# LSTM recurrence on one core: TensorE's loop body cut from 16 steps to 4, the projection 3 steps ahead, the split x in a ring of four steps

## The chip, the cores and the metric

The kernel runs on one core of a Trainium2 chip. The metric is the device time of one execution in microseconds (us). The engines are TensorE (PE, with its weight loads as PEld), VectorE (DVE), ScalarE (ACT), GpSimd (POOL) and SyncE (SP, which issues the DMAs). They run their own instruction streams and meet at semaphores alone.

## What is computed

A residual LSTM layer: 32 rows, 128 steps, width 512. `cond_1024` is the first hidden state.

```python
xW = jnp.einsum('ntd,dg->ntg', x, Wx) + b
def step(carry, xw_t):
    prev_h, prev_c = carry
    a = xw_t + prev_h @ Wh
    i = jax.nn.sigmoid(a[:, :Hdim])
    f = jax.nn.sigmoid(a[:, Hdim:2 * Hdim])
    o = jax.nn.sigmoid(a[:, 2 * Hdim:3 * Hdim])
    g = jnp.tanh(a[:, 3 * Hdim:])
    next_c = f * prev_c + i * g
    next_h = o * jnp.tanh(next_c)
    return ((next_h, next_c), next_h)
...
return x + hs
```

## The kernel before

**Numbers and layout.** Every float32 product is made of three float16 ones. An operand is scaled by a power of two and split into a high part (HI) and the rest (LO); the products are HI by HI, HI by LO and LO by HI. One step's hidden state, 32 rows by 512, lies on 128 partitions as four blocks of 32. A step has 48 matmuls of the hidden state against `wh_part` (L624, "recurrent") and 48 of x against `wx_part` (L616, "product"), each writing 32 partitions by 512 columns of the step's bank in `gates`.

**The four loops.** TensorE issues `recurrent(s)` and behind it the product of step s + 7 (`AHEAD`), so that it has work while the other engines turn the gates of step s into the next hidden state. ScalarE's step: three activations of the gates (`if_act` L326, `g_act` L328, `o_act` L330), the tanh of c (`tc` L333), then `seed`, which refills the bank just read with the scaled bias for step s + 8 (L315), and in two steps of each eight `x_hi`, which writes the high part of half a chunk (a chunk is 8 steps; L303). VectorE's step: `fc`, `ig`, `c`, then the high part of the new hidden state (L486) and its transpose `hT` (L490, semaphore `hT_hi_ready`), then h itself (L494), the low part (L499), its transpose (L503), and only behind these the work on x: the maximum of a coming chunk (`x_max_half`), its transpose (`x_turn_half`), its scale (`x_scales`) and `x_lo`, which writes the low part of half a chunk (L443, semaphore `x_lo_ready`). GpSimd adds the residual (L264) and reduces a maximum over partitions once per chunk (`x_top_of`). SyncE streams x in and the result out.

**What sets the order.** Each engine's order is written out by hand in its block and is the order in which it executes. `x_part` holds two whole chunks of the split x, so `x_lo` of a chunk runs in the steps r = 5 and 6 of the chunk two before it (`x_lo(i, k + 2, ...)`); TensorE's first wait for it, in `x_half`, stands behind the recurrent group four steps later. TensorE's program is 16 steps written out, a loop of 6 iterations with 16 steps each, and 16 more written out (`last_step`), in which the 9 products left are spread over 15 steps. A step is 96 matmuls and 96 weight loads.

The functions that the diff touches:

Of the kernel before, what the change touches and what calls it, by code (L numbers as in the profile page):

```python
# [11 lines left out]
P = 128  # L12
# [5 lines left out]
BANKS = 8  # L18
AHEAD = 7
# [11 lines left out]
def lstm_kernel(nc: bass.Bass, x: bass.AP, h0: bass.AP, wx: bass.AP, wh: bass.AP, bias: bass.AP,  # L31
# [8 lines left out]
    ROUND = BANKS // HALVES  # L40
    MH = M // HALVES
    HB = CH // 2
    NCH = T // CH
# [11 lines left out]
    with ctx:  # L55
# [37 lines left out]
        x_scale = sb("x_scale", [P, 1], I32)  # L93
        x_turn = sb("x_turn", [P, CH, M, B], F32)
        x_part = sb("x_part", [P, 2, 2, CH, M, B], F16)
# [18 lines left out]

        gates = ctx.enter_context(nc.psum_tensor("gates", [P, BANKS, GC], F32))

# [57 lines left out]
        def bank(s, f):  # L174
            slot = (s // ROUND) % HALVES
            return gates[:, (s % ROUND) * HALVES + f, HC * slot:HC * slot + HC]

        def banks(s):
            slot = (s // ROUND) % HALVES
            first = (s % ROUND) * HALVES  # L180
            return gates[:, first:first + HALVES, HC * slot:HC * slot + HC]
# [105 lines left out]
        def _(act):  # L287
# [7 lines left out]
            def x_hi(i, k, half):  # L295
                if has_chunk(i, k):
                    n = chunk_of(i, k)
                    if half == 0:
                        act.wait_ge(x_scale_ready, n + 1)
                        act.wait_ge(x_turned, n + 1)  # L300
                        if not known(i) or n >= 2:
                            act.wait_ge(x_done, CH * n - CH)
                    act.activation(x_part[:, k % 2, HI, HB * half:HB * half + HB, :, :],  # L303
                                   x_turn[:, HB * half:HB * half + HB, :, :], ACT.Copy,
                                   scale=f32v(x_scale[:, :])).then_inc(x_hi_ready, 1)

            def seed(i, s):
                if has_step(i, s):
                    k = s // CH
                    if s % CH == 0:  # L310
                        act.wait_ge(x_scale_ready, chunk_of(i, k) + 1)
                        if known(i) and step_of(i, s) == CH:
                            act.wait_ge(bias_loaded, 16 * J * HALVES)
                    act.wait_ge(o_ready, HALVES * (step_of(i, s) - CH + 1))
                    act.activation(banks(s), bias_units[:, :, :], ACT.Copy,  # L315
                                   scale=seed_scale[:, k % 2:k % 2 + 1]).then_inc(seeded, 1)
# [21 lines left out]
            for half in range(2):  # L338
                x_hi(0, 0, half)
# [11 lines left out]
            for half in range(2):  # L351
                x_hi(0, 1, half)
# [9 lines left out]
        def _(dve):  # L362
# [43 lines left out]
            def x_turn_half(i, k, half):  # L406
                if has_chunk(i, k):
                    n = chunk_of(i, k)
                    if half == 0 and (not known(i) or n >= 1):
                        dve.wait_ge(x_hi_ready, 2 * n)  # L410
                        dve.wait_ge(x_lo_ready, 2 * n)
                    piece = nc.vector.transpose(  # L412
                        x_turn[:, HB * half:HB * half + HB, :, :].rearrange("p t m b -> p (t m b)"),
# [4 lines left out]
            def x_scales(i, k):  # L418
                if has_chunk(i, k):
# [11 lines left out]
                    power_over(x_scale[:, :], x_exp[:, :], MID).then_inc(x_link, 1)  # L431
                    dve.wait_ge(x_link, 4 * n + 4)
                    if known(i) and n == 0:
                        dve.sem_inc(x_scale_ready, 1)
                    else:
                        times(seed_scale[:, k % 2:k % 2 + 1], f32v(x_scale[:, :]), f32v(wx_scale[:, :]))\
                            .then_inc(x_scale_ready, 1)

            def x_lo(i, k, half):
                if has_chunk(i, k):  # L440
                    n = chunk_of(i, k)
                    dve.wait_ge(x_hi_ready, 2 * n + half + 1)
                    nc.vector.scalar_tensor_tensor(  # L443
                        out=x_part[:, k % 2, LO, HB * half:HB * half + HB, :, :].rearrange(
                            "p t m b -> p (t m b)"),
                        in0=x_turn[:, HB * half:HB * half + HB, :, :].rearrange("p t m b -> p (t m b)"),
                        scalar=f32v(x_scale[:, :]),
                        in1=x_part[:, k % 2, HI, HB * half:HB * half + HB, :, :].rearrange(
                            "p t m b -> p (t m b)"),
# [9 lines left out]
            def fix(s):  # L459
                dve.wait_ge(x_done, max(s + 1, AHEAD))  # L460
                nc.vector.scalar_tensor_tensor(
                    out=banks(s), in0=banks(s), scalar=first_ratio[:, :], in1=bias_first[:, :, :],
                    op0=ALU.mult, op1=ALU.add).then_inc(fixed, 1)

            def step(i, s):
# [5 lines left out]
                for f in range(HALVES):  # L471
# [11 lines left out]
                    if not last:  # L483
# [5 lines left out]
                        dve.wait_ge(h_hi_ready, mine)  # L489
                        nc.vector.transpose(  # L490
# [17 lines left out]
                if known(i) and now < 2:  # L508
                    x_lo(0, 1, now)
# [31 lines left out]
            for half in range(2):  # L541
                x_lo(0, 0, half)
            dve.wait_ge(wx_scale_ready, 1)
            link(times(first_scale[:, :], f32v(x_scale[:, :]), f32v(wx_scale[:, :])))
# [64 lines left out]
        def _(pe):  # L609
# [3 lines left out]
            def x_product(s, f, a, b, m):  # L613
                for j in range(J):
                    to = bank(s, f)[Q * j:Q * j + Q, :]
                    last = nc.tensor.matmul(  # L616
                        to, x_part[:, s // CH % 2, a, s % CH, m, :], moving(wx_part, b, m, j, f),
# [11 lines left out]
            def x_half(i, s, f):  # L629
                k, r = s // CH, s % CH  # L630
                now = step_of(i, s)
                if f == 0 and (not known(i) or now >= CH):
                    pe.wait_ge(seeded, now - CH + 1)
                if f == 0 and r % HB == 0:
                    pe.wait_ge(x_lo_ready, 2 * chunk_of(i, k) + r // HB + 1)
                for a, b in ((HI, HI), (HI, LO), (LO, HI)):
                    for m in range(M):
                        last = x_product(s, f, a, b, m)
                if f == HALVES - 1:
                    last.then_inc(x_done, 1)  # L640

            def recurrent(i, s):
                now = step_of(i, s)
                if known(i) and now < CH:
                    pe.wait_ge(fixed, now + 1)
# [32 lines left out]
            def step(i, s):  # L678
                if not (known(i) and step_of(i, s) == 0):
                    recurrent(i, s)  # L680
                for f in range(HALVES):
                    x_half(i, s + AHEAD, f)

            left = (BODY - AHEAD) * HALVES
            given = [0]

            def last_step(s):
                recurrent(LAST, s)
                pe.wait_ge(seeded, min(step_of(LAST, s), T - CH))
                due = min(left, -(-left * (s + 1) // (BODY - 1)))  # L690
                while given[0] < due and (HALVES == 1 or AHEAD + given[0] // HALVES != s + ROUND):
                    x_half(LAST, AHEAD + given[0] // HALVES, given[0] % HALVES)
                    given[0] += 1

            pe.wait_ge(zeros_ready, 1)
            for n in range(BANKS):
# [3 lines left out]
            for m in range(M):  # L700
# [6 lines left out]
                for s in range(AHEAD):  # L707
                    for f in range(HALVES):
                        last = x_product(s, f, HI, LO, m)
                    if m == M - 1:  # L710
                        last.then_inc(x_done, 1)
# [34 lines left out]
```

## Time and profile before

| | us |
|---|---|
| median of 3 runs | 809.51 (807.33 to 813.42) |
| profiled execution, its own time | 810.92 |
| its span, first to last instruction | 809.1 |
| TensorE busy | 713.6 (88%), 12,296 matmuls |
| VectorE busy | 449.7 (56%) |
| ScalarE busy | 283.0 (35%) |
| GpSimd busy | 66.0 (8%) |

The mean granted TensorE clock is 0.939 of full speed. Busy times are sums over an engine's instructions; what they don't tell is which engine another one waits for.

### The profile page before, as it was taken

The numbers are of one execution on the slowest core, as the hardware profiler recorded it, in microseconds if no ns is written. First come the engines' busy times: TensorE is split into PE (matmuls) and PEld (weight loads), VectorE is DVE, ScalarE is ACT, GpSimd is POOL, SyncE is SP. The second block draws the span as 40 slices with busy tenths as digits, with TensorE's granted clock in tenths as the row PEclk, the third lists the DMA queues.
The fourth block names the chain that finished last, engine by engine and source line by source line (L and its number), as shares of the span: only waits on it lengthen the run. The fifth ranks groups of instructions, "written<-read, shape, count | busy, mean of one in ns | idle before, by whom it ended". The sixth has DMA issues, their size and how long they took to land.

```text
span 809.1 us, 28098 instructions
## 1 busy us (share of the span) xinstructions
PE 713.6 (88%) x12296; PEld 327.5 (40%) x12296; DVE 449.7 (56%) x1299; ACT 283.0 (35%) x702; POOL 66.0 (8%) x151
## 2 busy tenths in 40 slices
PE   1467999999997999699996999879996999988875
PEld 0223444444443444344442444334443444434332
DVE  3987656565663655355563556536553565644443
ACT  0753333433342334133341433423342333432221
POOL 0000001001010100001010000101000010100000
PEclk6687999999999999899997999989998999998998
DMA  9990121211112121201212011020212002020100
GB/s 201 218 169 2 28 55 28 51 32 23 35 30 55 28 53 28 56 2 28 54 28 56 28 32 34 22 53 28 54 28 56 2 2 54 2 53 2 28 15 14
DMA packets 54713, 35.80 MB, mean 44 GB/s; under 512 B 3776, under 2 KB 53568, under 8 KB 53568
## 3 DMA queue, kind: packets, MB, share of 16 engines
q1 hardware_dynamic: 54592, 33.90, 18.6%
q8 instruction: 111, 1.82, 1.0%
q14 instruction: 10, 0.08, 0.0%
HBM read 25.49 MB, written 8.39 MB: 42 GB/s over the span
## 4 chain that ended last, share of the span: by engine, by line
PE 78%; issue 8%; DVE 6%; SPq 4%; ACT 1%; DMA 1%; POOL 0%; POOLq 0%; ACTq 0%
PE gates L624 43%; PE gates L616 35%; SPq L189 2%; SPq L199 2%; DVE wh_part L384 1%; DMA x_raw<-in_x_dram 1%; ACT if_act L326 1%; DVE h_part L486 1%; DVE hT L490 1%; ACT tc L333 1%; DVE c L480 1%; DVE fc L474 1%; DVE ig L477 0%; SPq L228 0%; DVE h_part L499 0%
## 5 line engine op out<-in xcount | busy, mean ns | idle before, releaser
L624 PE MATMUL gates<-wh_part,hT 128*32 128x512 f16 x6144 | 377.3, 396 | 60.7 <-issue 30.9
L616 PE MATMUL gates<-wx_part,x_part 128*32 128x512 f16 x6144 | 357.4, 382 | 27.3 <-ACT wx_part L291 26.8
L624 PEld LDWEIGHTS gates<-wh_part,hT 128*32 128x32 f16 x6144 | 158.9, 99 | 273.7 <-issue 65.9
L616 PEld LDWEIGHTS gates<-wx_part,x_part 128*32 128x32 f16 x6144 | 167.6, 98 | 197.8 <-issue 35.9
L326 ACT ACTIVATE if_act<-gates,unscale 128x256 f32<-128x256 f32 x128 | 60.7, 474 | 432.4 <-PE gates L624 432.4
L474 DVE TENSOR_TENSOR fc<-if_act,c 128x128 f32<-128x128 f32 x128 | 37.4, 292 | 264.7 <-ACT if_act L326 264.7
L264 POOL TENSOR_TENSOR out_buf<-h,x_res 128x128 f32<-128x128 f32 x128 | 58.6, 461 | 585.7 <-DVE h L494 485.6
L315 ACT ACTIVATE gates<-bias_units,seed_scale 128x512 f32<-128x512 f32 x120 | 80.8, 674 | 0.0
L499 DVE SCALAR_TENSOR_TENSOR h_part<-h,h_scale,h_part 128x128 f16<-128x128 f32 x127 | 72.9, 574 | 4.5
L486 DVE SCALAR_TENSOR_TENSOR h_part<-tc,h_scale,o_act 128x128 f16<-128x128 f32 x127 | 45.4, 357 | 47.7 <-ACT tc L333 47.7
L333 ACT ACTIVATE tc<-c 128x128 f32<-128x128 f32 x128 | 39.6, 309 | 54.3 <-DVE c L480 54.3
L330 ACT ACTIVATE o_act<-gates,unscale 128x128 f32<-128x128 f32 x128 | 47.3, 370 | 0.0
L328 ACT ACTIVATE g_act<-gates,unscale 128x128 f32<-128x128 f32 x128 | 46.2, 361 | 0.0
L490 DVE STREAM_TRANSPOSE hT<-h_part 128x128 f16<-128x128 f16 x127 | 39.6, 312 | 4.4
L503 DVE STREAM_TRANSPOSE hT<-h_part 128x128 f16<-128x128 f16 x127 | 39.5, 311 | 4.4
L480 DVE TENSOR_TENSOR c<-fc,ig 128x128 f32<-128x128 f32 x128 | 37.3, 292 | 4.4
L477 DVE TENSOR_TENSOR ig<-if_act,g_act 128x128 f32<-128x128 f32 x128 | 37.4, 292 | 0.0
L494 DVE TENSOR_TENSOR h<-tc,o_act 128x128 f32<-128x128 f32 x128 | 35.1, 275 | 3.7 <-POOL out_buf L264 3.2
L443 DVE SCALAR_TENSOR_TENSOR x_part<-x_turn,x_scale,x_part 128x512 f16<-128x512 f32 x32 | 22.8, 714 | 0.0
L303 ACT ACTIVATE x_part<-x_turn,x_scale 128x512 f16<-128x512 f32 x32 | 22.4, 707 | 0.0
L396 DVE TENSOR_REDUCE x_max<-x_raw 128x1 f32<-128x512 f32 x32 | 20.7, 651 | 1.6 <-DMA x_raw<-in_x_dram 1.6
L412 DVE STREAM_TRANSPOSE x_turn<-x_raw 128x512 f32<-128x512 f32 x32 | 21.4, 673 | 0.1
(56 smaller groups left out, 103.5 us busy)
## 6 DMA issues: line engine op xcount, KB each, us to landing
x_raw<-in_x_dram SPq DMA_DIRECT2D x64, 128.0 KB, 2.8
x_res<-in_x_dram SPq DMA_DIRECT2D x64, 128.0 KB, 3.1
out_dram<-out_buf SPq DMA_DIRECT2D x60, 128.0 KB, 2.4
wx_raw<-in_L_cond_Wx_dram SPq DMA_DIRECT2D x16, 256.0 KB, 9.2
wh_raw<-in_L_cond_Wh_dram SPq DMA_DIRECT2D x16, 256.0 KB, 19.6
out_dram<-out_buf SPq DMA_DIRECT2D x8, 64.0 KB, 1.8
bias_units<-in_L_cond_b_dram SPq DMA_DIRECT2D x4, 64.0 KB, 24.7
h_in<-in_cond_dram SPq DMA_DIRECT2D x4, 16.0 KB, 14.4
```

The source lines that it names most:

```text
L264: pool.tensor_tensor(out=out_buf[:, k % 2, r, :], in0=h[:, s % 2, :], in1=x_res[:, k % 2, r, :], op=ALU.add).then_inc(out_ready, 1)
L315: act.activation(banks(s), bias_units[:, :, :], ACT.Copy, scale=seed_scale[:, k % 2:k % 2 + 1]).then_inc(seeded, 1)
L326: act.activation(if_act[:, u, f, :, :].rearrange("p a c -> p (a c)"), bank(s, f)[:, 0:2 * CW], ACT.Sigmoid, scale=back).then_inc(if_ready, 1)
L328: act.activation(g_act[:, u, f, :], bank(s, f)[:, 3 * CW:4 * CW], ACT.Tanh, scale=back).then_inc(g_ready, 1)
L330: act.activation(o_act[:, u, f, :], bank(s, f)[:, 2 * CW:3 * CW], ACT.Sigmoid, scale=back).then_inc(o_ready, 1)
L333: act.activation(tc[:, u, f, :], c[:, u, f, :], ACT.Tanh).then_inc(tc_ready, 1)
L474: nc.vector.tensor_tensor(out=fc[:, f, :], in0=if_act[:, u, f, 1, :], in1=c[:, 1 - u, f, :], op=ALU.mult)
L486: nc.vector.scalar_tensor_tensor(out=h_part[:, HI, CW * f:CW * f + CW], in0=tc[:, u, f, :], scalar=to_h, in1=o_act[:, u, f, :], op0=ALU.mu ...
L490: nc.vector.transpose(hT[:, 1 - u, HI, MH * f:MH * f + MH, :].rearrange("p m b -> p (m b)"), h_part[:, HI, CW * f:CW * f + CW]).then_inc(h ...
L499: nc.vector.scalar_tensor_tensor(out=h_part[:, LO, :], in0=h[:, u, :], scalar=to_h, in1=h_part[:, HI, :], op0=ALU.mult, op1=ALU.subtract). ...
L616: last = nc.tensor.matmul(to, x_part[:, s // CH % 2, a, s % CH, m, :], moving(wx_part, b, m, j, f), start=False, stop=False, skip_group_ch ...
L624: last = nc.tensor.matmul(to, hT[:, s % 2, a, m, :], moving(wh_part, b, m, j, f), start=False, stop=stop, skip_group_check=True)
```

## The change

TensorE's loop runs 31 times over 4 steps (`product(s + 3)`, then `recurrent(s + 1)`), the rest is written out. The products run 3 steps ahead in four banks of `gates`; `seed` refills for step s + 4. `x_part` is a ring of four steps, written in pieces of two steps: `due` says in which step a piece is written, `HI_STEP` = 4 steps ahead of its first use for the high part, `LO_STEP` = 3 for the low one. `x_turn` and `x_scale` now have two chunks. The opening makes the products of 3 steps, not 7.

```diff
-BANKS = 8
-AHEAD = 7
+PB = 4
+PIECE = PB // 2
+PIECES = CH // PIECE
+AHEAD = PB - 1
+HI_STEP = PB + PIECE - 2
+LO_STEP = HI_STEP - 1
...
+    LOOPS = (T - AHEAD) // PB
...
-        x_part = sb("x_part", [P, 2, 2, CH, M, B], F16)
+        x_turn = sb("x_turn", [P, 2, CH, M, B], F32)
+        x_part = sb("x_part", [P, 2, PB, M, B], F16)
...
+        def due(step, s, k):
+            return [(d, q) for d in range(3) for q in range(PIECES)
+                    if CH * (k + d) + PIECE * q - step == s]
...
+                    if not known(i) or PIECES * n + q >= 2:
+                        act.wait_ge(x_done, CH * n + PIECE * (q - 1))
...
-                seed(i, s + CH)
-                if r in (4, 5):
-                    x_hi(i, k + 2, r - 4)
+                seed(i, s + PB)
+                for d, q in due(HI_STEP, s, k):
+                    x_hi(i, k + d, q)
...
-                if known(i) and now < 2:
-                    x_lo(0, 1, now)
+                if known(i) and now == 0 and LO_STEP > 2 * PIECE:
+                    x_lo(0, 2 // PIECES, 2 % PIECES)
+                for d, q in due(LO_STEP, s, k):
+                    x_lo(i, k + d, q)
                 if r < 2:
                     x_max_half(i, k + 2, r)
...
-                if r in (2, 3):
-                    x_turn_half(i, k + 2, r - 2)
-                if r == 3:
+                if r in (3, 4):
+                    x_turn_half(i, k + 2, r - 3)
+                if r == 4:
                     x_scales(i, k + 2)
-                if r in (5, 6):
-                    x_lo(i, k + 2, r - 5)
...
+            def product(i, s):
+                now = PB * i + s
+                pe.wait_ge(seeded, now + 1)
+                if s % PIECE == 0:
+                    pe.wait_ge(x_lo_ready, PB // PIECE * i + s // PIECE + 1)
...
             first_recurrent()
-            for s in range(BODY):
-                step(0, s)
-            with pe.Fori(1, LAST) as i:
-                for s in range(BODY):
-                    step(i, s)
-            for s in range(BODY):
-                last_step(s)
+            with pe.Fori(0, LOOPS) as i:
+                for s in range(PB):
+                    product(i, s + AHEAD)
+                    recurrent(i, s + 1)
+            for s in range(T - 1 - PB * LOOPS):
+                if PB * LOOPS + s + AHEAD < T:
+                    product(LOOPS, s + AHEAD)
+                recurrent(LOOPS, s + 1)
```

The new order on TensorE. `[waits ...]` names the semaphores that an instruction waits for. First the kernel before, three steps of its loop body:

```order
L624 MATMUL gates<-wh_part,hT 32x512 [waits hT_lo_ready]
L624 MATMUL gates<-wh_part,hT 32x512 x15
L635 REGISTER_ALU [waits seeded]
L616 MATMUL gates<-wx_part,x_part 32x512 [waits x_lo_ready]
L616 MATMUL gates<-wx_part,x_part 32x512 x47
L649 REGISTER_ALU
L624 MATMUL gates<-wh_part,hT 32x512 [waits hT_hi_ready]
L624 MATMUL gates<-wh_part,hT 32x512 x31
L624 MATMUL gates<-wh_part,hT 32x512 [waits hT_lo_ready]
L624 MATMUL gates<-wh_part,hT 32x512 x15
L616 MATMUL gates<-wx_part,x_part 32x512 [waits seeded]
L616 MATMUL gates<-wx_part,x_part 32x512 x47
```

Then the changed kernel, the first half of its loop body (the second half repeats it):

```order
L701 ISA
L626 MATMUL gates<-wx_part,x_part 32x512 [waits seeded]
L626 MATMUL gates<-wx_part,x_part 32x512 x47
L655 REGISTER_ALU
L634 MATMUL gates<-wh_part,hT 32x512 [waits hT_hi_ready]
L634 MATMUL gates<-wh_part,hT 32x512 x31
L634 MATMUL gates<-wh_part,hT 32x512 [waits hT_lo_ready]
L634 MATMUL gates<-wh_part,hT 32x512 x15
L641 REGISTER_ALU
L643 ISA [waits seeded]
L626 MATMUL gates<-wx_part,x_part 32x512 [waits x_lo_ready]
L626 MATMUL gates<-wx_part,x_part 32x512 x47
```

The order of products and recurrent groups is the same; a wait on `x_lo_ready` stood ahead of every fourth product and now stands ahead of every second.

The new order on VectorE. The kernel before, step r = 5 of a chunk, from the high transpose on:

```order
L490 STREAM_TRANSPOSE hT<-h_part 128x128 [waits h_hi_ready]
L494 TENSOR_TENSOR h<-tc,o_act 128x128 [waits out_ready]
L499 SCALAR_TENSOR_TENSOR h_part<-h,h_scale,h_part 128x128 [waits h_ready]
L503 STREAM_TRANSPOSE hT<-h_part 128x128 [waits h_lo_ready]
L442 REGISTER_ALU
L443 SCALAR_TENSOR_TENSOR x_part<-x_turn,x_scale,x_part 128x512 [waits x_hi_ready]
```

The changed kernel, step 3, which writes the low part of steps 6 and 7 (the even steps have no such row):

```order
L482 TENSOR_TENSOR fc<-if_act,c 128x128 [waits if_ready]
L485 TENSOR_TENSOR ig<-if_act,g_act 128x128 [waits g_ready]
L488 TENSOR_TENSOR c<-fc,ig 128x128 [waits ig_ready]
L494 SCALAR_TENSOR_TENSOR h_part<-tc,h_scale,o_act 128x128 [waits tc_ready]
L500 STREAM_TRANSPOSE hT<-h_part 128x128 [waits h_hi_ready]
L504 TENSOR_TENSOR h<-tc,o_act 128x128 [waits out_ready]
L509 SCALAR_TENSOR_TENSOR h_part<-h,h_scale,h_part 128x128 [waits h_ready]
L513 STREAM_TRANSPOSE hT<-h_part 128x128 [waits h_lo_ready]
L450 SCALAR_TENSOR_TENSOR x_part<-x_turn,x_scale,x_part 128x256 [waits x_hi_ready]
```

The low part of x stands in the same place of a step, half as large, in every second step in place of two of eight, and three steps ahead of its use.

## Rows read from the trace of the kernel before

**Rows 1.** The page: TensorE's busy time, and the last-ended chain by engine.

```profile
PE 713.6 (88%) x12296; PEld 327.5 (40%) x12296; DVE 449.7 (56%) x1299; ACT 283.0 (35%) x702; POOL 66.0 (8%) x151
...
PE 78%; issue 8%; DVE 6%; SPq 4%; ACT 1%; DMA 1%; POOL 0%; POOLq 0%; ACTq 0%
```

**Rows 2.** Timeline, one step in the loop: start us, us, engine, line, instructions, [idle before].

```profile
286.01 2.77 PE L624 MATMUL gates<-wh_part,hT 128*32 128x512 f16 x48
...
286.85 0.31 DVE L503 STREAM_TRANSPOSE hT<-h_part 128x128 f16<-128x128 f16 x1
287.08 0.71 DVE L443 SCALAR_TENSOR_TENSOR x_part<-x_turn,x_scale,x_part 128x512 f16<-128x512 f32 x1
...
288.61 2.76 PE L616 MATMUL gates<-wx_part,x_part 128*32 128x512 f16 x48
288.84 0.47 ACT L326 ACTIVATE if_act<-gates,unscale 128x256 f32<-128x256 f32 x1 [3.03 <-PE gates L624]
...
290.99 0.31 DVE L490 STREAM_TRANSPOSE hT<-h_part 128x128 f16<-128x128 f16 x1
...
291.35 2.77 PE L624 MATMUL gates<-wh_part,hT 128*32 128x512 f16 x48
...
292.19 0.31 DVE L503 STREAM_TRANSPOSE hT<-h_part 128x128 f16<-128x128 f16 x1
```

**Rows 3.** Groups by line: count, busy us, mean ns of one, idle before.

```profile
L486 DVE SCALAR_TENSOR_TENSOR h_part<-tc,h_scale,o_act 128x128 f16<-128x128 f32 x127 | 45.4, 357 | 47.7 <-ACT tc L333 47.7
...
L443 DVE SCALAR_TENSOR_TENSOR x_part<-x_turn,x_scale,x_part 128x512 f16<-128x512 f32 x32 | 22.8, 714 | 0.0
...
L461 DVE SCALAR_TENSOR_TENSOR gates<-gates,first_ratio,bias_first 128x512 f32<-128x512 f32 x8 | 5.7, 729 | 0.0
```

**Rows 4.** The chain of waits, around the first and last back edge: start, us, what.

```profile
236.03 2.75 PE gates L624 x48
238.78 2.59 PE gates L616 x48
241.37 5.92 issue
...
253.98 2.77 PE gates L624 x48
...
612.06 2.75 PE gates L624 x48
...
631.47 2.77 PE gates L624 x48
```

**Rows 5.** Who waited for whom, whole span: us in total, times, longest.

```profile
PE gates L624 <- issue: 30.9, 5, 6.5
...
PE gates L624 <- DVE hT L490: 16.2, 7, 2.7
...
PE gates L624 <- DVE gates L461: 3.3, 1, 3.3
...
DVE h L494 <- POOL out_buf L264: 3.2, 4, 1.8
```

**Rows 6.** Stretches: us, busy by engine, granted clock after the counts, DMA.

```profile
727.65:731.90 4.25, 4.25 (x48) 2.02 (x52) 0.99 (x3) 0.00 (x0) 0.46 (x1) 0.60 0.01 4
...
770.20:775.50 5.30, 5.30 (x96) 2.73 (x96) 2.52 (x9) 1.30 (x4) 0.45 (x1) 1.00 0.01 2
623.50:631.40 7.90, 7.90 (x96) 3.03 (x96) 1.50 (x6) 1.89 (x5) 0.00 (x0) 0.67 0.09 24
```

**Rows 7.** The page: instruction queues, whole span: packets, MB, share.

```profile
q8 instruction: 111, 1.82, 1.0%
q14 instruction: 10, 0.08, 0.0%
```

**Rows 8.** DMA view from 250 to 760 us: all queues that moved anything.

```profile
q1 hardware_dynamic: 30722, 14.81, 12.1%
q8 instruction: 77, 1.26, 1.1%
```

More of the change, by code:

```diff
@@ L92, in lstm_kernel @@
         x_exp = sb("x_exp", [P, 1], I32)
-        x_scale = sb("x_scale", [P, 1], I32)
-        x_turn = sb("x_turn", [P, CH, M, B], F32)
-        x_part = sb("x_part", [P, 2, 2, CH, M, B], F16)
+        x_scale = sb("x_scale", [P, 2], I32)
+        x_turn = sb("x_turn", [P, 2, CH, M, B], F32)
+        x_part = sb("x_part", [P, 2, PB, M, B], F16)
         seed_scale = sb("seed_scale", [P, 2], F32)
@@ L113, in lstm_kernel @@
         zeros = sb("zeros", [P, GC], F16)
-        gates = ctx.enter_context(nc.psum_tensor("gates", [P, BANKS, GC], F32))
+        gates = ctx.enter_context(nc.psum_tensor("gates", [P, PB * HALVES, GC], F32))
         wx_in = [sem(f"wx_in{m}") for m in range(M)]
@@ L174, in bank @@
         def bank(s, f):
-            slot = (s // ROUND) % HALVES
-            return gates[:, (s % ROUND) * HALVES + f, HC * slot:HC * slot + HC]
+            return gates[:, s % PB * HALVES + f, 0:HC]
         def banks(s):
-            slot = (s // ROUND) % HALVES
-            first = (s % ROUND) * HALVES
-            return gates[:, first:first + HALVES, HC * slot:HC * slot + HC]
+            first = s % PB * HALVES
+            return gates[:, first:first + HALVES, 0:HC]
+        def due(step, s, k):
+            return [(d, q) for d in range(3) for q in range(PIECES)
+                    if CH * (k + d) + PIECE * q - step == s]
         block = ctx.enter_context(nc.Block())
@@ L293, in weight_hi, with x_hi @@
                                    scale=f32v(scale[:, :])).then_inc(ready, 1)
-            def x_hi(i, k, half):
+            def x_hi(i, k, q):
                 if has_chunk(i, k):
                     n = chunk_of(i, k)
-                    if half == 0:
+                    if q == 0:
                         act.wait_ge(x_scale_ready, n + 1)
                         act.wait_ge(x_turned, n + 1)
[L301 to L305, printed above, removed]
+                    if not known(i) or PIECES * n + q >= 2:
+                        act.wait_ge(x_done, CH * n + PIECE * (q - 1))
+                    act.activation(x_part[:, HI, q % 2 * PIECE:q % 2 * PIECE + PIECE, :, :],
+                                   x_turn[:, k % 2, PIECE * q:PIECE * q + PIECE, :, :], ACT.Copy,
+                                   scale=f32v(x_scale[:, k % 2:k % 2 + 1])).then_inc(x_hi_ready, 1)
             def seed(i, s):
@@ L311, in seed @@
                         act.wait_ge(x_scale_ready, chunk_of(i, k) + 1)
-                        if known(i) and step_of(i, s) == CH:
-                            act.wait_ge(bias_loaded, 16 * J * HALVES)
-                    act.wait_ge(o_ready, HALVES * (step_of(i, s) - CH + 1))
+                    if known(i) and step_of(i, s) == PB:
+                        act.wait_ge(bias_loaded, 16 * J * HALVES)
+                    act.wait_ge(o_ready, HALVES * (step_of(i, s) - PB + 1))
+                    first = known(i) and step_of(i, s) < CH
                     act.activation(banks(s), bias_units[:, :, :], ACT.Copy,
-                                   scale=seed_scale[:, k % 2:k % 2 + 1]).then_inc(seeded, 1)
+                                   scale=first_scale[:, :] if first else seed_scale[:, k % 2:k % 2 + 1])\
+                       .then_inc(seeded, 1)
             def step(i, s):
@@ L333, in step @@
                     act.activation(tc[:, u, f, :], c[:, u, f, :], ACT.Tanh).then_inc(tc_ready, 1)
-                seed(i, s + CH)
-                if r in (4, 5):
-                    x_hi(i, k + 2, r - 4)
-            for half in range(2):
-                x_hi(0, 0, half)
+                seed(i, s + PB)
+                for d, q in due(HI_STEP, s, k):
+                    x_hi(i, k + d, q)
+            act.sem_inc(seeded, PB)
+            for q in range(2):
+                x_hi(0, 0, q)
             act.wait_ge(wx_scale_ready, 1)
@@ L350, in _ @@
                 weight_hi(wh_raw, wh_part, wh_scale, m, wh_hi_ready)
-            for half in range(2):
-                x_hi(0, 1, half)
+            x_hi(0, 2 // PIECES, 2 % PIECES)
             for s in range(BODY):
@@ L408, in x_turn_half @@
                     n = chunk_of(i, k)
-                    if half == 0 and (not known(i) or n >= 1):
-                        dve.wait_ge(x_hi_ready, 2 * n)
-                        dve.wait_ge(x_lo_ready, 2 * n)
+                    if half == 0 and (not known(i) or n >= 2):
+                        dve.wait_ge(x_lo_ready, PIECES * (n - 1))
                     piece = nc.vector.transpose(
-                        x_turn[:, HB * half:HB * half + HB, :, :].rearrange("p t m b -> p (t m b)"),
+                        x_turn[:, k % 2, HB * half:HB * half + HB, :, :].rearrange("p t m b -> p (t m b)"),
                         x_raw[:, k % 2, HB * half:HB * half + HB, :].rearrange("p t c -> p (t c)"))
@@ L430, in x_scales @@
                     dve.wait_ge(x_link, 4 * n + 3)
-                    power_over(x_scale[:, :], x_exp[:, :], MID).then_inc(x_link, 1)
+                    power_over(x_scale[:, k % 2:k % 2 + 1], x_exp[:, :], MID).then_inc(x_link, 1)
                     dve.wait_ge(x_link, 4 * n + 4)
@@ L435, in x_scales, with x_lo @@
                     else:
-                        times(seed_scale[:, k % 2:k % 2 + 1], f32v(x_scale[:, :]), f32v(wx_scale[:, :]))\
-                            .then_inc(x_scale_ready, 1)
-            def x_lo(i, k, half):
+                        times(seed_scale[:, k % 2:k % 2 + 1], f32v(x_scale[:, k % 2:k % 2 + 1]),
+                              f32v(wx_scale[:, :])).then_inc(x_scale_ready, 1)
+            def x_lo(i, k, q):
                 if has_chunk(i, k):
-                    n = chunk_of(i, k)
-                    dve.wait_ge(x_hi_ready, 2 * n + half + 1)
+                    dve.wait_ge(x_hi_ready, PIECES * chunk_of(i, k) + q + 1)
+                    a = q % 2 * PIECE
                     nc.vector.scalar_tensor_tensor(
[L444 to L449, printed above, removed]
+                        out=x_part[:, LO, a:a + PIECE, :, :].rearrange("p t m b -> p (t m b)"),
+                        in0=x_turn[:, k % 2, PIECE * q:PIECE * q + PIECE, :, :].rearrange("p t m b -> p (t m b)"),
+                        scalar=f32v(x_scale[:, k % 2:k % 2 + 1]),
+                        in1=x_part[:, HI, a:a + PIECE, :, :].rearrange("p t m b -> p (t m b)"),
                         op0=ALU.mult, op1=ALU.subtract).then_inc(x_lo_ready, 1)
@@ L460, in fix @@
                 dve.wait_ge(x_done, max(s + 1, AHEAD))
-                nc.vector.scalar_tensor_tensor(
-                    out=banks(s), in0=banks(s), scalar=first_ratio[:, :], in1=bias_first[:, :, :],
-                    op0=ALU.mult, op1=ALU.add).then_inc(fixed, 1)
+                if s < PB:
+                    nc.vector.scalar_tensor_tensor(
+                        out=banks(s), in0=banks(s), scalar=first_ratio[:, :], in1=bias_first[:, :, :],
+                        op0=ALU.mult, op1=ALU.add).then_inc(fixed, 1)
+                else:
+                    times(banks(s), banks(s), first_ratio[:, :]).then_inc(fixed, 1)
             def step(i, s):
@@ L489, in step @@
                         dve.wait_ge(h_hi_ready, mine)
+                        if known(i) and now < CH - 1 and f == 0:
+                            dve.wait_ge(fixed, now + 2)
                         nc.vector.transpose(
@@ L540, in _ @@
             power_over(wx_scale[:, :], wx_exp[:, :], MID).then_inc(wx_scale_ready, 1)
-            for half in range(2):
-                x_lo(0, 0, half)
+            for q in range(2):
+                x_lo(0, 0, q)
             dve.wait_ge(wx_scale_ready, 1)
-            link(times(first_scale[:, :], f32v(x_scale[:, :]), f32v(wx_scale[:, :])))
+            link(times(first_scale[:, :], f32v(x_scale[:, 0:1]), f32v(wx_scale[:, :])))
             link(power_over(seed_inv[:, :], i32v(first_scale[:, :]), 0))
@@ L627, in h_product @@
                 return last
[L629 to L640, printed above, removed]
+            def product(i, s):
[3 more added lines that the diff above has]
+                    pe.wait_ge(x_lo_ready, PB // PIECE * i + s // PIECE + 1)
+                for f in range(HALVES):
+                    for a, b in ((HI, HI), (HI, LO), (LO, HI)):
+                        for m in range(M):
+                            last = x_product(s, f, a, b, m)
+                last.then_inc(x_done, 1)
             def recurrent(i, s):
-                now = step_of(i, s)
-                if known(i) and now < CH:
-                    pe.wait_ge(fixed, now + 1)
+                now = PB * i + s
                 for f in range(HALVES):
@@ L676, in first_recurrent @@
                     h_product(0, f, HI, LO, M - 1, stop=True).then_inc(gates_done, 1)
[L678 to L693, printed above, removed]
             pe.wait_ge(zeros_ready, 1)
-            for n in range(BANKS):
+            for n in range(PB * HALVES):
                 nc.tensor.matmul(gates[:, n, :], zeros[:, 0:P], zeros[:, :], start=True, stop=False,
```

6 lines of the change are left out of this document (2 added, 4 removed).

## The prediction

> **What bounds the kernel now.** I read the page's busy line first: TensorE is busy 88% of the span, and the chain that ended last is 78% TensorE and 8% "issue", time in which it waited for nothing that the profile shows [rows 1]. Then the timeline of one step [rows 2]. The recurrent group of a step starts at 286.01, the product behind it at 288.61, the next recurrent group at 291.35: a step is 5.34 us. The product keeps TensorE for 2.59 of it [rows 4]. In the same time the gates go round: `if_act` starts at 288.84, the high transpose `hT` starts at 290.99 and ends at 291.30, and the recurrent group starts 0.05 later. So the round of the gates and the product are almost equally long, and a step has no slack in which a late product could hide. The third view is the list of waits: TensorE's five "issue" waits sum to 30.9 us, 6.5 at most [rows 5]. They stand at the five back edges of the 16-step loop [rows 4].
>
> **Part 1: where the low part of x now stands.** This decides the sum. The wait for `x_lo_ready` is in the same place on TensorE, ahead of the product, and the product is in the same place, between two recurrent groups. Take the product of an even step p. It is issued behind the recurrent group of step p - 3. The changed kernel writes the low part of x for steps p and p + 1 in VectorE's step p - 3 (`LO_STEP` = 3), behind everything else of that step: gates, c, both parts of the hidden state, both transposes. But that step of VectorE begins only when the recurrent group of p - 3 has ended. So the product, which was there to cover the round of the gates, now starts after it, and behind it in TensorE's order waits the recurrent group of p - 2, whose hidden state is long ready. Before, the write and the wait were four steps apart; now they are none. `x_hi`, four steps ahead, is in time.
>
> The price from [rows 2]: the low transpose starts at 292.19, and the x write followed the low transpose by 0.23 us one step earlier (286.85, 287.08), so it starts at 292.42. It has 256 columns now. The same kind of instruction takes 0.357 us on 128 columns and 0.714 us on 512 [rows 3]; by a straight line 0.48, so it ends at 292.90, and TensorE starts 0.05 later, at 292.95 in place of 288.61. The recurrent group follows 2.59 us behind, at 295.54 in place of 291.35: 4.19 us late. Even steps p from 4 to 126 are 62: **+260 us**. Bounds: 3.9 us each (242) if the low part before it takes 0.3 less than in this step, 4.4 each (273) if the semaphores cost more. In steps 1, 3 and 5 a `fix` of 0.729 us [rows 3] stands ahead of the x write: **+2 us**.
>
> **Part 2: the clock after such a gap.** TensorE now idles some 4.3 us in every second step. The rows show what that does at two sizes. In the last 16 steps of the kernel before, steps without a product leave six gaps of 2.65 us (with one small wait 16.2 over 7 times [rows 5]); the clock fell to its lower level of 1.2 GHz behind five of them. One such stretch is 4.25 us at a granted clock of 0.60, a loss of 0.40 x 4.25 = 1.7 us; the exception is full speed from 770.20 to 775.50 [rows 6]. So 1.4 us on average. After the back edges, gaps of about 6.2 us, the loss is larger: from the start of the recurrent group ahead of the edge to that behind the next one, less two steps of 5.34 us, is 7.27 us at the first (236.03 to 253.98) and 8.73 us at the last (612.06 to 631.47) [rows 4]; the three between, taken the same way, are 8.85, 9.36 and 7.74. All five sum to 42.0, of which 30.9 is the wait [rows 5], so 11.1, or 2.2 us each, is what the lower clock took (behind the last edge 0.67 granted over 7.9 us [rows 6]). A gap of 4.3 us lies between. I take 1.8 us, and it counts in full, since behind the gap come a product and a recurrent group with nothing beside them that ends later: 62 x 1.8 = **+112 us**, between 74 (1.2 each) and 160 (2.6 each).
>
> **Part 3: the back edges.** The body of 16 steps is 3,072 matmuls and weight loads, the new one 768. The queue that feeds TensorE brought 111 packets of 16.4 KB for 24,592 of them [rows 7], about 222 for each packet, so the old body spans about 13 packets, the new one three to five. It matters whether a loop of that length is fetched anew at each turn. The other engines show one that is not: in the 510 us from 250 to 760 they turn round their own loops about six times while the second instruction queue (8 KB a packet, 10 in the whole span [rows 7]) moves nothing at all [rows 8]; VectorE's body there has some 160 instructions (1,299 in 128 steps [rows 1]), at the 74 bytes of the first queue's ratio 12 KB, more than one of its packets. TensorE's queue moved 77 packets in that stretch, its body being far too long to stay. I take the new body as resident: the five edges and their lower clock go, **-42 us**, and 30 new edges cost 0 to 0.6 us each, since the engine that issues can run a little ahead of the array; I take 0.15, **+4 us**.
>
> The Trainium skill, "Runtime: NRT & Kernel Launch", section "Instruction fetch mechanics", speaks for both ends. It gives TensorE an instruction memory of 128 KiB, 2,048 instructions, in which 768 would stay; but also says that a taken branch to a target outside the current window of two pages of 16 KiB stalls on a fetch, which the new body of about three pages would break. By the first sentence this part is -38 us; by the second it is rival B.
>
> **Part 4: the rest.** The last 16 steps had six steps without a product and five falls of the clock; now the loop covers 124 steps and two are left at the end: 5 x 1.7 = **-8.5 us**. VectorE's waits on GpSimd's additions, 3.2 us in four [rows 5], belong to steps that follow each other quickly while GpSimd reduces a maximum; the longer steps hide them: **-3 us**. The opening makes products for 3 steps, not 7; but TensorE waited 3.3 us for `fix` after them [rows 5], so their end was not what the opening waited for: 0. The four banks: `seed` for step s + 4 stands in ScalarE's step s, and TensorE asks for it behind the recurrent group of s + 1, the same distance as before: 0. `x_turn` and `x_scales` stand one step later, behind the x write, and are needed a chunk later: 0.
>
> **Sum.** 809.1 + 260 + 2 + 112 - 42 + 4 - 8.5 - 3 = 1133.6 us of span; with the 1.8 us around it that the profiled execution has (810.92 less 809.1), **1135 us**. That execution was 1.4 us above the median of the runs shown, which is nothing beside the terms.
>
> **The rivals.**
> B, the new loop is not resident. Each of 30 edges then costs what the old five did, 8.4 us with its clock: 252 in place of 4, **1383 us**. For it: the only back edges of TensorE in the trace all stall. Against it: [rows 8]. 14 in 100; a partial stall of 2 us an edge would still be inside my range.
> C, the wait does not bind: TensorE would have banked products enough, or the low part be written early enough, for the round to cover the product as now. Then only the gains are left: 809.1 - 42 + 4 - 8.5 - 3, with 1.8 around it **761 us**, the faster side. It decides at one point, whether the write lands ahead of the end of the recurrent group p - 3. In the listed order it cannot, and no product stands between. 3 in 100.
> D, the clock does not come back within the 10.7 us of work between two gaps. Then all of that work takes twice as long, some 62 x 9 us beyond my term: **about 1700 us**. The full speed that returned after every gap of [rows 6] speaks against it. 2 in 100.
> My forecast has 81 in 100.
>
> **How the numbers follow.** The time is the forecast's. Its low end takes 3.9 us a pair (-18), 1.2 for the clock (-38) and free edges (-4): 1075. Its high end takes 4.4 a pair (+13), 2.6 for the clock (+48), 0.6 an edge (+14) and a few us for steps with both: 1215. That holds 8 in 10; B, C and D stay outside. A measurement of this kernel can tell about 1% from no change. Faster by over 1% is C, 3 in 100; within 1% has no case, 1 in 100; slower 96.
>
> **What would show it.** Steps alternate: one of about 5.3 us and one of 9.5 or more. TensorE's product (L626) has waits on the x write of VectorE (L450), 62 of them of about 4.2 us each, some 260 in all; that wait takes the place of "issue". The granted clock falls well below 0.939, to about 0.8, with falls behind most gaps. Between the two halves of a loop body and at its edge no wait on "issue" of 6 us is left, and the number of packets on TensorE's queue falls from 111 to about ten. The forecast is wrong in Part 1 if the waits are fewer or shorter than 4 us, in Part 2 if the clock stays near 0.94, in Part 3 if the packets stay near a hundred.

## The result and the profile after

The changed kernel takes 1157.8 us (median of 4 runs, 1157.39 to 1158.27) where the kernel before takes 808.42 us on the same chips: 1.431 times as long, 95% interval 1.424 to 1.438. The forecast was 1135 us, its range 1075 to 1215. The profiled execution took 1158.07 us with a span of 1156.3 us; the mean granted TensorE clock is 0.830, before 0.939.

The page first: busy times, TensorE's granted clock over 40 slices, TensorE's instruction queue, and the chain that ended last. They answer to [rows 1] and [rows 7].

```profile
PE 834.0 (72%) x12292; PEld 350.6 (30%) x12292; DVE 455.7 (39%) x1331; ACT 292.4 (25%) x739; POOL 65.9 (6%) x151
...
PEclk9868879888887978888887888797888888888787
...
q8 instruction: 6, 0.10, 0.0%
...
PE 69%; DVE 19%; ACT 5%; SPq 3%; issue 3%; DMA 1%; DVEq 0%; POOLq 0%; POOL 0%; ACTq 0%
```

VectorE's share of the chain went from 6 to 19%: the round of the gates now is part of it. TensorE's busy time rose by 120 us for four matmuls fewer, which is the clock. The packets on TensorE's queue fell from 111 to 6, and "issue" from 8 to 3%. The list of waits names the new one (us in total, times, longest), in the place of the "issue" wait of [rows 5]:

```profile
PE gates L626 <- DVE x_part L450: 259.6, 62, 5.0
```

Sixty-two waits, 4.19 us each on average (4.13 us in most, up to 5.0 in the first steps). One of them in the timeline, to be held against [rows 2]:

```profile
504.88 0.47 ACT L334 ACTIVATE if_act<-gates,unscale 128x256 f32<-128x256 f32 x1 [2.60 <-PE gates L634]
...
507.03 0.31 DVE L500 STREAM_TRANSPOSE hT<-h_part 128x128 f16<-128x128 f16 x1
...
508.23 0.31 DVE L513 STREAM_TRANSPOSE hT<-h_part 128x128 f16<-128x128 f16 x1
508.46 0.44 DVE L450 SCALAR_TENSOR_TENSOR x_part<-x_turn,x_scale,x_part 128x256 f16<-128x256 f32 x1
...
508.96 5.28 PE L626 MATMUL gates<-wx_part,x_part 128*32 128x512 f16 x48 [4.13 <-DVE x_part L450]
...
514.05 2.77 PE L634 MATMUL gates<-wh_part,hT 128*32 128x512 f16 x48
```

Before, the product started 0.23 us ahead of `if_act`; here it starts 4.08 us behind it, in the moment the x write is done, and the recurrent group that needed only the transpose of 507.03 starts at 514.05. The product itself takes 5.1 us, not 2.6. The window of it shows why (the figure behind the busy times is the granted clock):

```profile
508.96:514.05 5.09, 5.09 (x48) 1.93 (x52) 0.69 (x1) 0.00 (x0) 0.00 (x0) 0.50 0.00 0
```

The clock is at half, 1.2 GHz. By the starts of `if_act` over steps 8 to 120, a pair of steps takes 17.07 us on average; two of 5.34 and a late start of 4.19 would be 14.87, so 2.2 us a pair are the clock's.

### The profile page after: what moved, and what is told of

Read it like the earlier page. It is cut to its first block, busy times and chain, and to the rows that moved or that the text cites. A ratio compares the mean times of both kernels' runs of the same rounds, so it can differ in the third digit from the quotient of the medians.

```text
span 1156.3 us, 28328 instructions
## 1 busy us (share of the span) xinstructions
PE 834.0 (72%) x12292; PEld 350.6 (30%) x12292; DVE 455.7 (39%) x1331; ACT 292.4 (25%) x739; POOL 65.9 (6%) x151
## 3 DMA queue, kind: packets, MB, share of 16 engines
q1 hardware_dynamic: 54592, 33.90, 13.2%
## 4 chain that ended last, share of the span: by engine, by line
PE 69%; DVE 19%; ACT 5%; SPq 3%; issue 3%; DMA 1%; DVEq 0%; POOLq 0%; POOL 0%; ACTq 0%
PE gates L626 39%; PE gates L634 30%; DVE h_part L509 4%; ACT if_act L334 3%; DVE x_part L450 2%; DVE h_part L494 2%; ACT tc L341 2%; DVE c L488 2%; DVE hT L500 2%; DVE fc L482 2%; DVE ig L485 2%; SPq L195 2%; SPq L205 1%; DVE h L504 1%; DMA x_raw<-in_x_dram 1%
## 5 line engine op out<-in xcount | busy, mean ns | idle before, releaser
L626 PE MATMUL gates<-wx_part,x_part 128*32 128x512 f16 x6144 | 488.4, 484 | 287.9 <-DVE x_part L450 259.6
L634 PE MATMUL gates<-wh_part,hT 128*32 128x512 f16 x6144 | 368.0, 389 | 26.9 <-DVE gates L467 13.8
L626 PEld LDWEIGHTS gates<-wx_part,x_part 128*32 128x32 f16 x6144 | 187.0, 116 | 558.8 <-DVE x_part L450 290.3
L634 PEld LDWEIGHTS gates<-wh_part,hT 128*32 128x32 f16 x6144 | 163.1, 101 | 238.4 <-issue 39.4
L509 DVE SCALAR_TENSOR_TENSOR h_part<-h,h_scale,h_part 128x128 f16<-128x128 f32 x127 | 76.8, 605 | 4.5
L504 DVE TENSOR_TENSOR h<-tc,o_act 128x128 f32<-128x128 f32 x128 | 32.0, 250 | 0.4 <-ACT tc L341 0.4
L309 ACT ACTIVATE x_part<-x_turn,x_scale 128x256 f16<-128x256 f32 x65 | 31.9, 493 | 0.0
L450 DVE SCALAR_TENSOR_TENSOR x_part<-x_turn,x_scale,x_part 128x256 f16<-128x256 f32 x64 | 28.4, 445 | 0.0
```

The costliest lines, as they stand in the source:

```text
L509: nc.vector.scalar_tensor_tensor(out=h_part[:, LO, :], in0=h[:, u, :], scalar=to_h, in1=h_part[:, HI, :], op0=ALU.mult, op1=ALU.subtract). ...
L626: last = nc.tensor.matmul(to, x_part[:, a, s % PB, m, :], moving(wx_part, b, m, j, f), start=False, stop=False, skip_group_check=True)
L634: last = nc.tensor.matmul(to, hT[:, s % 2, a, m, :], moving(wh_part, b, m, j, f), start=False, stop=stop, skip_group_check=True)
```

## The experiments

Two of them in which only the place of the x write moves, then those on the clock, then those on the loop. The ratio behind each time is to the kernel before, on the same chips, with its 95% interval. "The early kernel" is the first of them, with the x write one step earlier. One difference is in all of them, also where the short diffs don't show it: they leave out the second writing of one high part, which the changed kernel makes twice (its L309 ran 65 times, not 64).

**The x write one step earlier.**

```diff
-LO_STEP = HI_STEP - 1
+LO_STEP = HI_STEP
...
-            x_hi(0, 2 // PIECES, 2 % PIECES)
             for s in range(BODY):
                 step(0, s)
```

> The changed kernel with one number changed: the low part of x is written four steps ahead of its use (one step of VectorE earlier), and the piece of steps 4 and 5 has its high part written once, not twice. My theory (the round of the gates now stands between the recurrent group and its product) gives all 62 waits of TensorE on the x write gone, the granted clock above 0.93, and about 761 us: 1158 less 62 x 6.33. Rival: the ring, the four banks or the short loop cost something by themselves; then it stays above 800 us, with waits on ScalarE's refills or on issue in TensorE's list.

Measured: 763.6 us, 0.945 of the kernel before (0.941 to 0.949), granted clock 0.98. (1158 less 62 x 6.33 is 765.5, not the 761 that was written.) No wait on the x write is left in TensorE's list. A row of VectorE in the timeline, and TensorE's rows beside it:

```profile
503.42 0.44 DVE L449 SCALAR_TENSOR_TENSOR x_part<-x_turn,x_scale,x_part 128x256 f16<-128x256 f32 x1
```

```profile
502.35 2.77 PE L633 MATMUL gates<-wh_part,hT 128*32 128x512 f16 x48
504.95 2.76 PE L625 MATMUL gates<-wx_part,x_part 128*32 128x512 f16 x48
507.69 2.77 PE L633 MATMUL gates<-wh_part,hT 128*32 128x512 f16 x48
```

The write has ended 1.1 us before the product that follows, and the next recurrent group comes 5.34 us behind the one at 502.35. One step of VectorE is worth 394 us. The rival would have stayed above 800 us and falls: the ring, the four banks and the short loop together are 46 us faster than the kernel before.

**The x write behind the high transpose, in the same step.**

```diff
                             h_part[:, HI, CW * f:CW * f + CW]).then_inc(hT_hi_ready, 1)
+                for d, q in due(LO_STEP, s, k):
+                    x_lo(i, k + d, q)
                 dve.wait_ge(out_ready, now + 1)
...
-                for d, q in due(LO_STEP, s, k):
-                    x_lo(i, k + d, q)
                 if r < 2:
```

> The changed kernel with the x write of the same step moved ahead: behind the high transpose, ahead of h and the low part of the hidden state. TensorE is released by the x write some 1.2 us earlier in each of 62 steps, gap 2.9 us. By the theory of the late write: 1158 - 62 x 1.2 = 1084 us with the clock's loss as it is, and about 1034 us if the clock's loss falls to the 1.4 us that gaps of 2.65 us cost in the kernel before. Rival: the wait is for something other than the x write (a refill, the ring's free slot): then no change, 1158.

Measured: 943.6 us (1.167, 1.162 to 1.172), granted clock 0.98. The timeline of a late step and the list of waits:

```profile
503.60 0.47 ACT L334 ACTIVATE if_act<-gates,unscale 128x256 f32<-128x256 f32 x1 [2.60 <-PE gates L633]
...
505.75 0.31 DVE L499 STREAM_TRANSPOSE hT<-h_part 128x128 f16<-128x128 f16 x1
505.98 0.44 DVE L449 SCALAR_TENSOR_TENSOR x_part<-x_turn,x_scale,x_part 128x256 f16<-128x256 f32 x1
...
506.48 2.77 PE L625 MATMUL gates<-wx_part,x_part 128*32 128x512 f16 x48 [2.93 <-DVE x_part L449]
...
509.08 2.76 PE L633 MATMUL gates<-wh_part,hT 128*32 128x512 f16 x48
```

```profile
PE gates L625 <- DVE x_part L449: 181.7, 62, 2.9
```

The same 62 waits, each 1.2 us shorter, as expected: TensorE follows the x write wherever it stands. The clock was not as expected. It falls behind the first two gaps, at 80 and 96 us, and behind none of the 60 after them (granted 1.00 from 113 to 900 us), so 214 us went in place of 74 to 124: 62 x 1.2 of the wait and 62 x 2.2 of the clock are 211.

**Zeros in the gap.** 16 matmuls of zeros ahead of each wait on the x write; the two later runs have 8 and 4 of them.

```diff
+        spare = ctx.enter_context(nc.psum_tensor("spare", [P, GC], F32))
...
                 if s % PIECE == 0:
+                    for _ in range(16):
+                        nc.tensor.matmul(spare[:, :], zeros[:, 0:P], zeros[:, :], start=True, stop=True,
+                                         skip_group_check=True)
                     pe.wait_ge(x_lo_ready, PB // PIECE * i + s // PIECE + 1)
```

> The changed kernel with 16 matmuls of zeros (128x512, into a bank that nobody reads) ahead of each wait on the x write: 3.5 us of work in a gap of 4.3 us, so the wait on the x write shrinks to under 1 us but the product starts as late as before. They compute nothing of the result. If 2.2 us a pair are the clock's and nothing else, the granted clock rises above 0.95 and the time is about 1158 - 62 x 2.2 = 1022 us. Rival: TensorE is slow behind a wait for another reason (its queue has to fill again), or the clock falls whatever the work is: then 1140 to 1160 us.

Measured: 1017.1 us (1.258, 1.252 to 1.263), granted clock 0.98. More work, 141 us less time: the loss behind the gap is the clock's. What is left over the early kernel, 253.5 us, is the late start: 4.09 us for each of 62. So the two terms of the forecast are separated.

> As the run with 16 matmuls of zeros ahead of each wait on the x write, but 4: TensorE idles some 3.3 us in every second step, the product starts as late as in the changed kernel. The gap of 4.1 us cost 2.2 us of clock a pair of steps, the gap of 2.9 us in the run with the x write moved ahead cost none. If the length of the gap decides, with a bound between 2.9 and 4.1, this gives either 1158 (no gain) or 1022 us (all of it). If the loss grows with the gap step by step, about 1075 us.

> The same with 8 matmuls of zeros, a gap of about 2.4 us, shorter than the one of 2.65 us behind which the clock fell five times in six in the last 16 steps of the kernel before. If the length of the gap alone decides, it must be free like the gap of 2.9 us: about 1018 us, granted clock 0.98. If the places of the gaps in time decide (every 14.8 us here, every 13.6 us in the run with the x write moved ahead), the clock may fall in some: 1020 to 1100 us.

Measured: 1092.9 us with 4 (1.349, 1.344 to 1.353) and 1089.6 us with 8 (1.347, 1.343 to 1.352), granted clock 0.92 in both. With 4, none of the three times expected came out (1158, 1022, 1075); with 8 it is the second case, in which the places of the gaps in time matter. The waits of the two, in this order:

```profile
PE gates L626 <- DVE x_part L450: 198.1, 62, 3.8
```

```profile
PE gates L626 <- DVE x_part L450: 144.1, 62, 3.0
```

Gaps of 3.2 and 2.3 us (the mean of 62) cost the same: the pairs take 16.02 and 15.98 us against 14.78 with 16 matmuls, 1.2 us of clock each. The gap of 2.93 us with the x write behind the transpose cost nothing. The table sets them beside each other; pairs are by the starts of `if_act` over steps 8 to 120, and the pair at full clock is that with 16 matmuls of zeros, or two steps and the gap.

| run | gap, us | pair, us | pair at full clock | loss to the clock | stretches at half clock from 75 us on |
|---|---|---|---|---|---|
| changed kernel | 4.19 | 17.07 | 14.8 | 2.3 | 65 |
| 4 matmuls of zeros | 3.2 | 16.02 | 14.8 | 1.2 | 46 |
| 8 matmuls of zeros | 2.3 | 15.98 | 14.8 | 1.2 | 44 |
| 16 matmuls of zeros | 0.5 | 14.78 | 14.8 | 0 | 3 |
| x write behind the transpose | 2.93 | 13.64 | 13.6 | 0 | 4 |

Neither "the length decides" nor "the loss grows with the length" holds for all five. A gap of 2.93 us every 13.6 us is free, one of 2.3 us every 14.8 to 16 us is not. The 1.2 us are an average. In one and the same trace, behind gaps of one length, the product takes 4.4 us in some places and 2.8 in others. Two such pairs of rows, first with 4 matmuls of zeros, then with 8:

```profile
261.64 4.43 PE L626 MATMUL gates<-wx_part,x_part 128*32 128x512 f16 x48 [3.16 <-DVE x_part L450]
278.16 2.77 PE L626 MATMUL gates<-wx_part,x_part 128*32 128x512 f16 x48 [3.16 <-DVE x_part L450]
```

```profile
274.45 4.46 PE L626 MATMUL gates<-wx_part,x_part 128*32 128x512 f16 x48 [2.30 <-DVE x_part L450]
307.77 2.77 PE L626 MATMUL gates<-wx_part,x_part 128*32 128x512 f16 x48 [2.30 <-DVE x_part L450]
```

The product is slow behind 44 of the 62 gaps with 4 matmuls and behind 42 with 8, at about 1.7 us each: 75 and 71 us, against 75.8 and 72.5 in the whole time. In the changed kernel it is slow behind all 62, with 16 matmuls behind none. Length and the work beside the gap are the same within each trace, so neither alone decides: where a gap falls in time has a part. Between the runs the work beside the gaps differs too (the zeros are whole-array matmuls, the product's are four narrow ones beside each other); what that does was not tried, and which places in time are free was not worked out.

**The length of the loop's body.** The early kernel, with 8, 12 and 16 steps to a turn:

```diff
-    LOOPS = (T - AHEAD) // PB
+    UB = 2 * PB          # 3 * PB and 4 * PB in the others
+    LOOPS = (T - AHEAD) // UB
...
             with pe.Fori(0, LOOPS) as i:
-                for s in range(PB):
+                for s in range(UB):
                     product(i, s + AHEAD)
                     recurrent(i, s + 1)
```

> The kernel with the early x write, its TensorE loop written out to 16 steps a turn (7 turns, 6 back edges), everything else the same. If a back edge of a body this long costs what it did in the kernel before, 8.4 us with its clock, this is 50 us slower than the loop of 4 steps: about 811 us, with some 95 to 110 packets on TensorE's instruction queue. Rival: the edges of the kernel before stalled for something else, and this is within 10 us of the loop of 4.

> The kernel with the early x write, its TensorE loop written out to 8 steps a turn (15 turns): 1,536 matmuls and weight loads. If a body of this length still stays in TensorE's instruction memory: as the loop of 4 steps, 764 us, and about 10 packets on its queue. If not, 14 edges of 5.8 us (what the 6 edges of the loop of 16 steps cost): 845 us and about 100 packets.

> The kernel with the early x write, its TensorE loop written out to 12 steps a turn (10 turns, 9 back edges): 2,304 matmuls and weight loads. The loop of 8 steps (1,536) stayed in the instruction memory, that of 16 (3,072) did not. If 2,304 stay too: 764 us and about 15 packets. If not: 9 edges of 5.8 us, 816 us, and about 100 packets.

| steps a turn | instructions | back edges | time, us | ratio to before | packets on TensorE's queue |
|---|---|---|---|---|---|
| 4 | 768 | 30 | 763.6 | 0.945 (0.941 to 0.949) | 6 |
| 8 | 1,536 | 14 | 764.2 | 0.943 (0.941 to 0.946) | 12 |
| 12 | 2,304 | 9 | 806.7 | 0.997 (0.994 to 0.999) | 114 |
| 16 | 3,072 | 6 | 798.5 | 0.986 (0.980 to 0.992) | 108 |

Bodies of 4 and 8 steps stay in TensorE's instruction memory, and their edges cost nothing that can be seen; 12 and 16 are fetched anew at each turn. An edge that misses costs 34.9 / 6 = 5.8 us with 16 steps and 42.5 / 9 = 4.7 us with 12, counted over the kernel with 4 or 8. In the kernel before it was 8.4 us [rows 4]. The 764 us set for a resident body of 8 steps came out. The 811 us set for 16 steps and the 816 for 12 were too slow, by 12 and 9 us; the rival for 16, within 10 us of the loop of 4, falls too. The starts of `if_act` say the same: the steps that hold an edge are longer than 5.34 us by 41.8 us in all in the kernel before (five edges), 33.0 with 16 steps (six) and 40.7 with 12 (nine). The difference shows at an edge of the kernel with 16 steps, TensorE's rows:

```profile
337.32 2.77 PE L634 MATMUL gates<-wh_part,hT 128*32 128x512 f16 x48
342.69 1.68 PE L626 MATMUL gates<-wx_part,x_part 128*32 128x512 f16 x25 [2.60 <-ACT gates L323]
346.88 1.51 PE L626 MATMUL gates<-wx_part,x_part 128*32 128x512 f16 x23 [2.51 <-issue]
347.98 2.56 PE L634 MATMUL gates<-wh_part,hT 128*32 128x512 f16 x21
```

There are two stalls, one at the branch and one 25 matmuls on. (The profile puts the first down to ScalarE's refill; the one that this product needs had been done since 337.11.) This edge is the one with the longest pair: over the six edges the first stall is 2.2 to 3.1 us and the second 0.2 to 2.5, 4.0 us together on average; with 12 steps they are 1.9 to 2.6 and 0.1 to 1.9, 3.5 together. The recurrent groups at 337.32 and 347.98 are 10.66 us apart, 5.3 more than a step, so the stalls count in full. In the kernel before the edge stood between a product and a recurrent group, and the stall was a single one of 6.2 us on average; why it is shorter behind a recurrent group was not tried.

**The last two steps.** The early kernel has two steps without a product at its end, 7.0 us each. Zeros ahead of their recurrent groups:

```diff
                     product(LOOPS, s + AHEAD)
+                else:
+                    for _ in range(10):
+                        nc.tensor.matmul(spare[:, :], zeros[:, 0:P], zeros[:, :], start=True, stop=True,
+                                         skip_group_check=True)
                 recurrent(LOOPS, s + 1)
```

> The kernel with the early x write, with 10 matmuls of zeros (into a bank that nobody reads) ahead of each of the last two recurrent groups, which have no product ahead of them; in its trace they take 4.46 us each in place of 2.77 since the clock has fallen. If the clock then stays up: 3.4 us less, 760 us. Rival: the clock falls all the same, or the zeros delay the groups: 764 us or more.

Measured: 760.6 us (0.940, 0.937 to 0.942; 5 runs). TensorE's rows of the last steps:

```profile
741.81 2.33 PE L710 MATMUL spare<-zeros 128*128 128x512 f16 x10
744.44 2.77 PE L634 MATMUL gates<-wh_part,hT 128*32 128x512 f16 x48 [0.30 <-DVE hT L500]
747.15 2.33 PE L710 MATMUL spare<-zeros 128*128 128x512 f16 x10
749.78 2.77 PE L634 MATMUL gates<-wh_part,hT 128*32 128x512 f16 x48 [0.30 <-DVE hT L500]
```

Both groups take 2.77 us; in the early kernel's trace they took 4.46 each. That is the 3.4 us expected; the whole time fell by 3.0, though the intervals of the two ratios overlap. This is the fastest kernel of the study, 6% under the kernel before.

## Why the prediction was right, point by point

**Part 1, the late low part of x: right in mechanism and size.** 4.19 us a pair was the working, 260 us the term and 2 more for the first steps; the list of waits has 259.6 us in 62 waits, the first steps included, and the run with 16 zeros puts the two together at 253.5 us. The x write took 0.443 us, not 0.48. Moving the write by one step takes all of it away, moving it within the step takes away what it is moved.

**Part 2, the clock: right in kind, too small.** 1.8 us a pair and 112 us were set; measured are 2.2 to 2.3 us, 136 to 141 us. With the 16 matmuls of zeros as the measure the miss is 29 us; less the 8.5 by which Part 1 was too large, and with 2 us of Parts 3 and 4, that is the error of the sum (1133.6 forecast, 1156.3 measured, both spans). So the forecast was nearer than its clock term, since two errors were of opposite sign. The term that missed is the value taken between two rows by the length of the gap. The runs show that length orders the loss badly: 1.2 us for gaps of 2.3 and 3.2, nothing for 2.93, 2.3 for 4.19, and within one trace 1.7 or nothing for the same length. The 1.4 us average of the six gaps at the end of the kernel before [rows 6] did not carry over to a regular rhythm of gaps either. The range held because its upper bound for this term was 2.6 us.

**Part 3, the back edges: right in kind and nearly in size.** A gain of 42 us and a cost of 4 were set. The first was from the edges of the kernel before. The runs give 35 us for six edges in the new place; another 11 us lie between the kernel before (809.5) and the one with 16 steps a turn (798.5). The two traces, 13.2 us apart, show where: 8.8 us in the steps with an edge (41.8 in five against 33.0 in six) and 5.6 in the last 15 steps, where the clock falls five times against two. The new edges cost about nothing: with 14 edges or with 30 the time is the same. Rival B had the wrong side of the argument: the second instruction queue's silence [rows 8] did carry over. Of the two sentences of the Trainium skill, "Runtime: NRT & Kernel Launch", section "Instruction fetch mechanics", the runs agree with the first: 2,048 instructions lie between the 1,536 that stay and the 2,304 that don't. The second, the window of two pages, does not hold for TensorE here: 1,536 instructions, about seven packets of the queue by the 222 instructions each of the prediction, were run fifteen times with 12 packets in all.

**Part 4, the rest: one miscount.** Of the five falls of the clock at the end I took all away, but the two steps left without a product keep theirs; the last run gives 1.7 us for each. The wait on GpSimd is gone from VectorE's list, as set. The opening costs nothing, as set: `if_act` of the first step starts at 69.5 us, 69.4 before. In the early kernel, where no late write hides them, parts 3 and 4 sum to 761.0 - 809.1 = -48.1 us of span, forecast -49.5.

**The rivals.** C, the case in which the wait doesn't bind, was priced at 761 us; the early kernel, which makes it true by one number, takes 763.6. D did not happen: the clock came back between the gaps, if late.

## What to carry to other kernels

When a ring gets shorter, write down for each producer in which step of its own engine it stands and behind what, and for the consumer behind which instruction of its own it waits: "three steps ahead" was zero steps here, since the producer's step starts when the consumer's step ends. A shorter loop body and late data can hide in one change: the same change held a gain of 45 us and a loss of nearly 400. An idle gap on TensorE can cost more than its length (here 2.3 us more for one of 4.2), and a cheap test of that is to fill it with matmuls of zeros.

## What the runs showed of the hardware

- TensorE's loop of 1,536 matmuls and weight loads ran with 12 packets on its instruction queue and edges that can't be seen in the time; 2,304 ran with 114 packets, at 4.7 us an edge.
- A missed edge is two stalls 25 matmuls apart, 4.0 us together on average with 16 steps a turn and 3.5 with 12; in the kernel before, where the edge stood between a product and a recurrent group, it was one of 5.9 to 6.5 us with up to 2.9 us of lower clock behind it.
- 60 of 62 gaps of 2.93 us left the clock at its upper level, 2.4 GHz (granted 1.00 from 113 to 900 us); 62 gaps of 2.3 us in another rhythm and beside other work cost 73 us, with a slow product behind 42 of them. Adding 16 matmuls to each of 62 gaps made the kernel 141 us faster.
